# A two-layer attention kernel: the first two contexts of the first cross-attention loaded in the set-up, with their statistics taken at the opening of the self-attention

## What was changed

The tiles `raw`, `stats`, `mv`, `ve`, `rstd` and the semaphores of the first cross-attention are allocated before the set-up and live until the end of that cross-attention; `mv` and `rstd` are now double. The loads of items 0 and 1 are issued behind those of the parameters and of the mask. VectorE takes the statistics of both items in step -3 of the self-attention, GpSimd their `rstd` in step -2, behind `block_keys` of pair 1. The cross-attention of layer 0 begins with `normalise_first`. The waits around `mv` and `rstd` in later items follow the double buffers, with `ve` still single.

```diff
 # set-up, SyncE, behind the mask
+                for u in range(2):
+                    load_context(nc, sp, ctx, c0["raw"][u], u, c0["m"][f"loaded{u}"])
                 sp.wait_ge(m["mask_loaded"], 32)
...
 # self_attention, gpsimd_step
             block_keys(pool, p + 3, 1 - u)
+        if isinstance(p, int) and p == -2:
+            for q in range(2):
+                context_deviation(nc, pool, s, c0["ve"], c0["rstd"][q], q, c0["m"])
...
 # self_attention, vector_step
+        if isinstance(p, int) and p == -3:
+            for q in range(2):
+                context_statistics(nc, dve, c0["raw"][q], c0["stats"][q], q, q, range(NT), c0["m"])
+                context_variances(nc, dve, c0["stats"][q], c0["mv"][q], c0["ve"], q, c0["m"])
...
+def context_variances(nc, dve, stats, mv, ve, q, m):
+    if not (isinstance(q, int) and q == 0):
+        dve.wait_ge(m["rstd_done"], q)
+    if not (isinstance(q, int) and q < 2):
+        dve.wait_ge(m["normed"], q - 1)
+    wait_alone(dve, m["gates"], m["stat"], NT * (q + 1))
+    for n in range(NT):
+        nc.vector.bn_aggr(mv[:, n, :], stats[:, n, :]).then_inc(m["aggr"], 1)
+    dve.wait_ge(m["aggr"], NT * (q + 1))
+    nc.vector.tensor_scalar(ve[:, :], mv[:, :, 1], EPS, None, ALU.add).then_inc(m["ve_done"], 1)
+
+def context_deviation(nc, pool, s, ve, rstd, q, m):
+    if not (isinstance(q, int) and q < 2):
+        pool.wait_ge(m["normed"], q - 1)
+    pool.wait_ge(m["ve_done"], q + 1)
+    nc.gpsimd.tensor_tensor(rstd[:, :], ve[:, :], s["minus_half"][0:JP, :], ALU.pow
+                            ).then_inc(m["rstd_done"], 1)
...
 # cross_attention, the blocks of SyncE, GpSimd and VectorE
-            load(sp, 0, 0)
-            load(sp, 1, 1)
+            if layer == 1:
+                load(sp, 0, 0)
+                load(sp, 1, 1)
             copy_queries(sp, 0, 0, True)
             copy_queries(sp, 1, 1, True)
             if layer == 0:
                 sp.wait_ge(m["normed"], 1)
                 load(sp, 2, 0)
...
             block_queries(pool, 0, 0, True)
-            if layer == 0:
-                reciprocal_deviation(pool, 0)
             expand_queries(pool, 0, 0, True)
...
             if layer == 0:
-                row_statistics(dve, 0, 0, range(NT))
-                variances(dve, 0, 0, True)
-                row_statistics(dve, 1, 1, range(NT))
                 normalise_first(dve)
-                variances(dve, 1, 1, False)
```

More of the change, by code:

```diff
@@ L83, in build @@
         ps = stack.enter_context(nc.psum_tensor("ps", [128, 8, 512], F32))
-        with ExitStack() as own:
[L87 to L104, removed]
+        with ExitStack() as first:
+            c0 = {"m": first.enter_context(semaphores(nc, "c0_", CROSS_NAMES)),
+                  "raw": [first.enter_context(nc.sbuf_tensor(f"c0_raw{u}", [JP, NT, C], F32)) for u in range(2)],
+                  "stats": [first.enter_context(nc.sbuf_tensor(f"c0_stats{u}", [JP, NT, 6], F32)) for u in range(2)],
+                  "mv": [first.enter_context(nc.sbuf_tensor(f"c0_mv{u}", [JP, NT, 2], F32)) for u in range(2)],
+                  "ve": first.enter_context(nc.sbuf_tensor("c0_ve", [JP, NT], F32)),
+                  "rstd": [first.enter_context(nc.sbuf_tensor(f"c0_rstd{u}", [JP, NT], F32)) for u in range(2)]}
+            with ExitStack() as own:
+                before_cross(nc, s, own, ps, x, ctx, mask, w, c0)
+            with ExitStack() as own:
+                cross_attention(nc, s, own, ps, ctx, 0, c0)
@@ new lines, in build, with before_cross @@
+        with ExitStack() as own:
+            after_cross(nc, s, own, ps, 0, out)
+        with ExitStack() as own:
+            cross_attention(nc, s, own, ps, ctx, 1, None)
+        with ExitStack() as own:
+            after_cross(nc, s, own, ps, 1, out)
+def before_cross(nc, s, own, ps, x, ctx, mask, w, c0):
+    for name, shape in (("wqkv", [C, 3 * C]), ("wproj", [C, C]), ("wproj_heads", [C, GH, C]), ("w1", [C, FF]), ("w2", [C, 4, C]),
+                        ("ed_wkv", [C, 2 * C]), ("b1_cols", [C, 4]), ("causal", [128, T]),
+                        ("causal_low", [128, T]), ("wq0", [C, C]), ("x_all", [PT, NP, C])):
+        s[name] = own.enter_context(nc.sbuf_tensor(name, shape, F32))
+    s["pad"] = own.enter_context(nc.sbuf_tensor("pad", [128, NP, T], U8))
+    setup(nc, s, own, ps, x, ctx, mask, w, c0)
+    with ExitStack() as inner:
+        inputs = {name: inner.enter_context(nc.sbuf_tensor(name, shape, F32)) for name, shape in (
+            ("a_qT", [C, TOK]), ("a_kT", [C, B, T]), ("a_v", [T, B, C]), ("a_x_b", [PT, NP, C]))}
+        with ExitStack() as own:
+            projections_and_ff(nc, s, own, ps, inputs)
+        with ExitStack() as own:
+            self_attention(nc, s, own, ps, inputs, c0)
@@ L129, with load_context, context_statistics, setup @@
 SCALE = [C ** -0.5, D ** -0.5]
-def setup(nc, s, own, ps, x, mask, w):
+CROSS_NAMES = ["loaded0", "loaded1", "stat", "aggr", "ve_done", "rstd_done", "centred", "normed", "transposed", "ctxT_done",
+                  "k_projected", "k_hi_done", "k_lo_done", "copied", "q_blk_done", "q_op_done", "max_scored",
+                  "max_done", "negmax_done", "max_turned", "max_rows", "v_projected", "v_read", "scored", "slot_read",
+                  "summed", "sums_read", "key_ones", "value_ones", "gates", "q_copied0", "q_copied1"]
+def load_context(nc, sp, ctx, raw, q, loaded):
+    sp.dma_start(raw[:, :, :].rearrange("p n d -> p (n d)").unsqueeze(1),
+                 ctx.rearrange("b (p n) d -> p b (n d)", p=JP)[:, bass.ds(q, 1), :]).then_inc(loaded, 16)
+def context_statistics(nc, dve, raw, stats, q, u, tiles, m):
+    if tiles[0] == 0:
+        dve.wait_ge(m[f"loaded{u}"], 8 * (q - u) + 16)
+    for n in tiles:
+        nc.vector.bn_stats(stats[:, n, :], raw[:, n, :]).then_inc(m["stat"], 1)
+def context_variances(nc, dve, stats, mv, ve, q, m):
[14 more added lines that the diff above has]
+                            ).then_inc(m["rstd_done"], 1)
+def setup(nc, s, own, ps, x, ctx, mask, w, c0):
     m = own.enter_context(semaphores(nc, "su_", ["loaded", "pad_zeroed", "mask_loaded", "consts", "consts_dve", "bias_ready", "folded"]))
@@ L476, in run_steps, with self_attention @@
         step(eng, i, i % 2, lambda k, i=i: 0 <= i + k < count)
-def self_attention(nc, s, own, ps, inputs):
+def self_attention(nc, s, own, ps, inputs, c0):
     def two(name, shape):
@@ L760, in _, with cross_attention @@
             run_steps(pe, tensor_step, -3, (2, NP - 4), NP + 2, NP)
-def cross_attention(nc, s, own, ps, ctx, layer):
+def cross_attention(nc, s, own, ps, ctx, layer, c0):
     def sb(name, shape, dt=F32):
         return own.enter_context(nc.sbuf_tensor(f"c{layer}_{name}", shape, dt))
-    raw = [sb(f"raw{u}", [JP, NT, C]) for u in range(2)]
+    raw = c0["raw"] if layer == 0 else [sb(f"raw{u}", [JP, NT, C]) for u in range(2)]
     xhat = [sb(f"xhat{u}", [JP, NT, C]) for u in range(2)] if layer == 0 else raw
[L779 to L782, removed]
+    if layer == 0:
+        stats, mv, ve, rstd = c0["stats"], c0["mv"], c0["ve"], c0["rstd"]
     ctxT = sb("ctxT", [C, J])
@@ L795, in cross_attention @@
     k_bias = s["kv_bias"][:, 0:1] if layer == 0 else s["cols"][:, BK:BK + 1]
[L797 to L801, removed]
+    m = c0["m"] if layer == 0 else own.enter_context(semaphores(nc, "c1_", CROSS_NAMES))
     CPY = 3 * G * 16
@@ L813, in cross_attention @@
     source_ready = (lambda q, u: (m["normed"], q + 1)) if layer == 0 else loaded
-    ctx_rows = ctx.rearrange("b (p n) d -> p b (n d)", p=JP)
     PROLOGUE_SLOTS, ITEM_SLOTS = 6, 16
@@ L836, in load @@
     def load(sp, q, u):
-        sp.dma_start(raw[u][:, :, :].rearrange("p n d -> p (n d)").unsqueeze(1),
-                     ctx_rows[:, bass.ds(q, 1), :]).then_inc(m[f"loaded{u}"], 16)
+        load_context(nc, sp, ctx, raw[u], q, m[f"loaded{u}"])
     def copy_keys(sp, q, u, first):
@@ L880, in ones_of_values @@
         nc.gpsimd.memset(v_op[u][:, :, :], 1.0).then_inc(m["value_ones"], 1)
[L882 to L885, removed]
     def normalise_first(dve):
@@ L890, in normalise_first @@
         for n in range(NT):
-            xh = nc.vector.tensor_scalar(xhat[0][:, n, :], raw[0][:, n, :], mv[:, n, 0:1], rstd[:, n:n + 1],
+            xh = nc.vector.tensor_scalar(xhat[0][:, n, :], raw[0][:, n, :], mv[0][:, n, 0:1], rstd[0][:, n:n + 1],
                                          ALU.subtract, ALU.mult)
@@ L895, in normalise, with variances @@
     def normalise(pool, q, u, first):
-        reciprocal_deviation(pool, q)
         if not first:
+            context_deviation(nc, pool, s, ve, rstd[u], q, m)
             pool.wait_ge(m["transposed"], 2 * (q - 1))
+        pool.wait_ge(m["rstd_done"], q + 1)
+        if first:
+            pool.wait_ge(m["normed"], 1)
         nc.gpsimd.tensor_tensor(xhat[u][:, :, :], raw[u][:, :, :],
-                                mv[:, :, 0:1].to_broadcast([JP, NT, C]), ALU.subtract
```

(9 more changed lines are left out.)

## The computation

```python
def layer0(tgt, src):
    x = layernorm(tgt, ln1_g, ln1_b)
    wei = softmax(mask(heads(x @ wq) @ heads(x @ wk).T * C ** -0.5))
    result = tgt + merge(wei @ heads(x @ wv)) @ sa_wproj + sa_bproj
    xq = layernorm(result, ln2_g, ln2_b)
    xs = layernorm(src, ln2_g, ln2_b)            # the context: 1500 rows of 128
    k2, v2 = split(xs @ ed_wkv)
    wei2 = softmax(heads(xq @ ed_wq) @ heads(k2).T * C ** -0.5)
    result = result + merge(wei2 @ heads(v2)) @ ed_wproj + ed_bproj
    return result + relu(layernorm(tgt, ln3_g, ln3_b) @ ff_w1 + ff_b1) @ ff_w2 + ff_b2

def layer1(q, ctx):                              # keys and values from ctx as it is
    return layernorm(q + merge(softmax(q_ @ k_.T / sqrt(8)) @ v_) @ Wo + bo) * ln_g + ln_b
```

## The kernel as it stood

| What | Before |
|---|---|
| Median of 3 runs | 1864.5 us (1864.39 to 1865.25) |
| The profiled execution: time, span | 1865.56 us, 1863.8 us |
| TensorE matmul, busy | 1674.4 us (90%) |
| VectorE, ScalarE, GpSimd, busy | 1344.9, 1150.4, 638.8 us |
| First instruction of the first cross-attention (a load of `raw`) | 236.78 us |
| Granted clock, 80 to 100 us (opening of the self-attention) | 0.59 |
| Granted clock, 234 to 262 us, TensorE busy there | 0.50, 0.55 us of 28 |
| Granted clock, 270 to 284 us | 1.00 |
| TensorE busy, 400 to 980 us | 574.58 us of 580 |

### Its profile

One profiled execution on the slowest core, in us unless ns is written; L12 is line 12 of the kernel. 1 busy time (PEld: TensorE's weight loads), 2 busy tenths in 40 slices (PEclk: granted clock), 3 DMA queues, 4 the chain that ended last, 5 costly groups with the idle time before them and its releaser, 6 DMA issues. The chain is left out here.

```text
span 1863.8 us, 57150 instructions
## 1 busy us (share of the span) xinstructions
PE 1674.4 (90%) x20836; PEld 1348.3 (72%) x20836; DVE 1344.9 (72%) x3027; ACT 1150.4 (62%) x1501; POOL 638.8 (34%) x577
## 2 busy tenths in 40 slices
PE   5677739999999999999998579999999999999994
PEld 4544427888888888888886458888888888888874
DVE  3478658888888888888873357777777777777755
ACT  2255535666666666666665546666666666666662
POOL 1278644444445555544440211111111111111103
PEclk9889969999999999999998889999999999999998
DMA  3000036665555555555651166666666666666630
GB/s 58 1 1 0 1 92 145 141 136 136 136 136 136 138 138 138 137 138 139 140 112 44 39 133 138 138 138 138 138 138 140 140 140 140 139 137 139 136 71 21
DMA packets 92241, 206.97 MB, mean 111 GB/s; under 512 B 53532, under 2 KB 59452, under 8 KB 92156
## 3 DMA queue, kind: packets, MB, share of 16 engines
q1 hardware_dynamic: 90188, 204.85, 49.6%
q10 hardware_dynamic: 1968, 0.96, 0.3%
HBM read 51.83 MB, written 0.92 MB: 28 GB/s over the span
## 5 line engine op out<-in xcount | busy, mean ns | idle before, releaser
L938 DVE TENSOR_REDUCE c_part_max<-ps 128x1 f32<-128x500 f32 x1344 | 827.6, 670 | 239.4 <-PE ps L1051 229.8
L971 ACT ACTIVATE c_probs<-ps 125x896 f32<-125x896 f32 x768 | 700.3, 916 | 220.5 <-PE ps L1075 141.9
L1075 PEld LDWEIGHTS ps<-c_q_op,c_k_op 103*125 103x125 f32 x3072 | 428.4, 189 | 154.2 <-issue 66.7
L1051 PE MATMUL ps<-c_k_hi,c_q_blk 128*128 128x500 f32 x1344 | 502.0, 443 | 5.0 <-DVE c_k_lo L929 2.8
L1075 PE MATMUL ps<-c_q_op,c_k_op 103*125 103x224 f32 x3072 | 479.0, 285 | 30.2 <-issue 13.5
L875 POOL TENSOR_TENSOR c_q_op<-c_q_parts,quad_mask 96x224 fp32r<-96x224 f32 x256 | 136.0, 560 | 875.4 <-DMA c_q_parts<-oT_all 671.3
L1091 PE MATMUL ps<-c_probs,c_v_op 125*32 125x168 f32 (+1 forms) x12288 | 324.0, 262 | 0.0
L1091 PEld LDWEIGHTS ps<-c_probs,c_v_op 125*32 125x32 f32 x12288 | 284.6, 111 | 43.1 <-ACT c_probs L971 15.1
L1051 PEld LDWEIGHTS ps<-c_k_hi,c_q_blk 128*128 128x128 f32 x1344 | 225.7, 190 | 79.0 <-DVE c_part_max L938 53.5
L1032 PE MATMUL ps<-c_ctxT,wk 128*128 128x500 f32 x384 | 197.3, 599 | 0.5 <-ACT c_ctxT L978 0.5
L1063 PE MATMUL ps<-wv,c_ctxT 128*125 128x128 f32 x1536 | 193.8, 276 | 0.0
(11 more groups left out here) (139 smaller groups left out, 1394.5 us busy)
## 6 DMA issues: line engine op xcount, KB each, us to landing
c_k_op<-c_k_hi SPq DMA_DIRECT2D x512, 187.5 KB, 5.5
c_raw<-in_ctx_dram SPq DMA_DIRECT2D x64, 750.0 KB
c_k_op<-c_k_lo SPq DMA_DIRECT2D x256, 187.5 KB, 5.6
c_q_parts<-q_hi SPq DMA_DIRECT2D x512, 7.0 KB, 4.0
c_q_parts<-oT_all SPq DMA_DIRECT2D x256, 7.0 KB, 2.8
x_all<-in_x_dram SPq DMA_DIRECT2D x1, 896.0 KB
out_dram<-p_yb SPq DMA_DIRECT2D x8, 112.0 KB, 1.8
w<-in_L_xattn_ff_w_dram ACTq DMA_DIRECT2D x1, 256.0 KB
```

Of the source, the lines that this page charges most:

```text
L938: nc.vector.tensor_reduce(part_max[:, i // 3, i % 3:i % 3 + 1], ps[:, 4 + i % 3, 0:JB], AX.X, ALU.max).then_inc(m["max_done"], 1)
L971: nc.scalar.activation(probs[(NT * u + n) % NB][:, :].rearrange("p (a n) -> p a n", a=2), ps[0:JP, 2 * k:2 * k + 2, 0:2 * GT], ACT.Exp).th ...
L1051: nc.tensor.matmul(ps[:, 4 + a, 0:JB], rows, k_hi[:, JB * a:JB * a + JB], start=True, stop=True).then_inc(m["max_scored"], 1)
L1075: mm = nc.tensor.matmul(ps[0:JP, 2 * k + g // 2, GT * (g % 2):GT * (g % 2) + GT], k_op[u][:, g, JP * n:JP * n + JP], q_op[u][:, g, :, :].r ...
```

## Forecast, written ahead of the run

TensorE was taken to bound the long middle of each cross-attention, so the first item's start counts. Terms -16.5 + 3.4 + 0.3, about -13 us, gave 1851.8 us, range 1847.5 to 1857.5.

## On the chip

Run time stayed within half a per cent, down by 0.2%.

| What | Before | After |
|---|---|---|
| Median, 22 runs each | 1863.99 us (1859.55 to 1871.21) | 1860.23 us (1856.45 to 1865.33) |
| Ratio, 95% interval | | 0.998, 0.9971 to 0.999 |
| Profiled execution: time, span | 1865.56, 1863.8 us | 1859.89, 1858.2 us |
| First cross-attention opens | 236.78 us | 240.19 us |
| Item 0's first transposes | 261.45 us | 246.10 us |

The kernel is faster by 3.8 us (1.9 to 5.4 by the interval). The forecast was about 13 us. The first transposes did come 15.35 us earlier, but the first scores only 2.55 us.

The account below looks back on a forecast made before the run.

Parts of the forecast that it names:

- What is taken out of the opening: First cross-attention: load, statistics and rstd leave item 0's chain; normalising starts at about 236.8, first transposes 16.5 to 19 us before 261.45.
- The later opening: Self-attention's opening: second variances wait for the first rstd, so first masking starts at about 88.9 instead of 85.48, 3.4 us later.
- The loads in the set-up: Set-up: the loads placed there may cost up to 1 us more; 0.3 us in the sum.
- The issue of the copies: SyncE, first cross-attention: query copies issued until about 252.7 instead of 253.45, key copies starting near 253.
- The late normalising of item 1: First cross-attention: GpSimd normalises item 1 only at about 259, which may hold TensorE for 2 us.
- the term of 16.5 us: First cross-attention: item 0's first scores, at 285.50 before, come 16 to 17 us earlier; -16.5 in the sum.
- Its way to the other side: Key copies queue behind item 2's load, item 1 late: 3 us gained at scores, 6 lost in self-attention; 1868 us; slower 0.03.
- unchanged distance: Items behind item 0 in the cross-attention follow at an unchanged distance.

## Afterwards

### Why the prediction was wrong

The forecast was 1851.8 us (1847.5 to 1857.5), from a kernel before of 1864.5: 16.5 us gained at item 0's first scores, 3.4 lost by a later opening of the stage, 0.3 by the loads in the set-up (these sum to 1851.7, not 1851.8). Measured were 1860.23, against 1863.99 for the kernel before. Point by point:

- **What is taken out of the opening: right, and somewhat larger.** Item 0 was to be normalised at once when the first cross-attention opens, its transposes 16.5 to 19 us earlier. From the opening to the transposes it now takes 5.9 us (240.19 to 246.10) instead of 24.7 (236.78 to 261.45), 18.8 us less. The normalising took 5.81 us instead of 8.13.
- **The later opening: right in size.** The masking in the self-attention was to start 3.4 us later, held by the wait of item 1's statistics for item 0's `rstd`. Counted from GpSimd's first `block_keys` it started 3.3 us later, and that wait is in the trace. But the added work would have cost something without it: with a tile of its own for item 1's variances, and so no such wait, the masking still started 1.7 us late. The cross-attention opened 3.4 us later.
- **The loads in the set-up, put at 0.3 us: too small to see.** The self-attention's first `block_keys` started at 78.3 to 79.9 us in the profiles of the four kernels with these loads (the changed one and three variants), at 78.3 and 78.7 in the two without.
- **The issue of the copies: right.** The query copies were to be issued until 252.7 and the key copies from about 253. Less the 3.4 us of the later opening, they were issued until 252.7 and from 253.3.
- **The late normalising of item 1, feared to hold TensorE for 2 us: it did not.** From the first transposes to the joined maxima of item 0 both kernels take 22.2 us.
- **The step that failed: "I expect the first scores 16 to 17 us earlier", the term of 16.5 us in the sum.** The later opening is a term of its own there, so this one is counted from the opening of the cross-attention: the scores stood 48.7 us behind it before and 42.8 after, 6.0 us earlier. Together with the later opening that makes the 2.55 us between 285.50 and 282.95. Of the 18.8 us gained up to the transposes, 12.8 went into a new wait, for the copies of the keys: without it the scores would have stood at 270.15. The prediction wrote that these copies now share the DMA engines with the load of item 2, but the sharing has no term in its sum. Its way to the other side did name this queue, with only 3 us gained at the scores; its other half, 6 us lost in the self-attention, did not come (3.3 us), and slower by over 0.2% had a chance of 0.03.

**The main cause of the small gain is the collision of the load of item 2 with the key copies of item 0.** The key copies bring item 0's keys to the second scoring; the load of item 2 fetches the context two sequences on. Taking item 0's context out of the opening brought the key copies forward by 13.8 us (270.47 to 256.70), but the load of item 2 stands behind the query copies of SyncE, and came forward by only 5.3 (261.42 to 256.11). Before, it had 9 us and was over before the copies began; now it is issued 0.6 us ahead of them. Its 125 packets lie on five DMA engines (by the sum of their durations, 5.2 engines' time), take 0.56 us instead of 0.26 while the other eleven engines copy keys, and hold those five until 271.5; their share of the key copies follows until 282.2, and TensorE waits 12.42 us for it. An estimate from these figures divides the cost: at 0.261 us a packet the load would have left its five engines 7.5 us sooner (25 packets each, 6.8 us instead of 14.3), so some 7.5 of the 12.4 us come from the two slowing one another, and the other 5 from five engines having both to serve.

This was shown in three ways, by the ratio of each kernel's time to that of the kernel before (0.998 for the change as it stands). With this load issued between the two sets of query copies, and nothing else altered, the scores started 13.9 us after the first key copy instead of 26.3, and the ratio was 0.992 (0.9895 to 0.9944), close to the forecast (1851.8 of 1864.5 us, 0.993). In the kernel before, with this load held back to the key copies and nothing else of the change, the scores started 26.0 us after the first key copy instead of 15.0, and the time rose by a ratio of 1.0049 (1.0027 to 1.0071). With the load left where the change put it but split into 112 and 13 partitions, which spreads it over all engines, the scores started 16.2 us after the first key copy and the ratio was 0.9916 (0.9887 to 0.9944).

One thing stays open. The profiled executions are 2.55 us apart at the first scores and 5.6 us at the end, where the prediction had the items follow at an unchanged distance. Of these 3 us, 2.0 come in layer 0 between the maxima of the second and the last item, and 1.5 between the two layers. That stretch of layer 0 took 687.0 and 688.0 us in the profiles of the two kernels with a single `mv` and `rstd`, 685.1 to 686.4 in the four that have both double. So the double buffers may be worth 1 to 2 us; no run has them alone, and the profiles of one kind differ by as much as 1.3. Medians are 3.8 us apart, and runs of the kernel before spread from 1859.55 to 1871.21 us.

### What to carry to other kernels

When a chain is pulled forward, look at which transfers move with it and by how much: two that were 9 us apart may meet, and the row to read is the DMA share, not GB/s (a load at 0.35 leaves two thirds idle and still blocks every copy that needs all 16 engines). The transfer here, with an outer dimension of 125, ran on five engines; split such a one as 112 and 13, or issue it in a gap, before trusting that the rest fits beside it. An order on the issuing queue that cost nothing while the engines waited elsewhere has to be read again once they don't.

### What the runs showed of the hardware beside that

- Copies within the on-chip memory and a load from the main memory slowed one another although, by the sums of their durations (5.2 and 11.1 engines), they lay on different DMA engines: load packets of 6144 bytes took 0.564 us instead of 0.261, copy packets of 6000 bytes 0.549 instead of 0.444. With the load spread over all engines and almost all of it done before the copies began, its packets took 0.388 us. Which shared resource does it no run here shows.
- The tiny operation for `ve` on VectorE (125x12) took 1.49 us while GpSimd was at `block_keys`, in the changed kernel and its three variants, and 0.17 us for the second item, after `block_keys` had ended. The statistics beside the same `block_keys` took 2.42 us, as with GpSimd idle. So a gap on one engine may not hold what its own rows price: two times 2.42 + 0.9 + 0.17 make 7.0 us, and 8.5 us were needed, 1.3 of the difference for this one operation.
- In the changed kernel with a tile of its own for item 1's variances, 2.7 us of lead over the changed kernel at the first item's scores were 0.5 us at the second item's maxima. There the granted clock had stayed at 0.50 for 23.9 us, until 9.7 us behind those scores, instead of 13.7 us, until 3.6 us behind them. The first 3.6 us at 0.50 cost nothing that shows: that stretch took 21.3 us, and 21.2 in the kernel before at 1.00.
